# Selective-scan towers: gate inside step 0, interleaved preparation, seven of 32 products by GpSimd, D u terms in steps 25 and 27

**Trace summary.** How to read it: one execution, slowest core, us unless ns; L and a number is a source line. 1 busy time by engine, 2 the same in 40 slices (tenths; PEclk the granted TensorE clock), 3 DMA queues, 4 the chain that set the end, 5 groups by cost and what they waited for, 6 DMA issues and landing times. The chain is left out here.

```text
span 20593.3 us, 188123 instructions
## 1 busy us (share of the span) xinstructions
PE 17524.2 (85%) x54582; PEld 9774.3 (47%) x54582; DVE 17981.6 (87%) x12567; ACT 12731.8 (62%) x25437; POOL 16899.9 (82%) x9478
## 2 busy tenths in 40 slices
PE   6678888888888888888888888888888888888879
PEld 3344444444444444444444444444444444444446
DVE  5559999999999999999999999999999999999942
ACT  6646666666666666666666666666666666666621
POOL 5548888888888888888888888888888888888820
PEclk7789999999999999999999999999999999999989
DMA  1113333333333333333333333333333333333310
GB/s 57 46 54 103 100 102 102 100 103 102 100 103 101 101 102 101 100 102 102 101 102 102 101 101 102 100 101 103 100 102 103 98 103 102 101 102 102 100 37 4
DMA packets 950636, 1930.79 MB, mean 94 GB/s; under 512 B 119772, under 2 KB 136296, under 8 KB 949064
## 3 DMA queue, kind: packets, MB, share of 16 engines
q1 hardware_dynamic: 949608, 1918.75, 33.8%
HBM read 1902.09 MB, written 16.22 MB: 93 GB/s over the span
## 5 line engine op out<-in xcount | busy, mean ns | idle before, releaser
L455 POOL TENSOR_TENSOR tw_W<-tw_dtu,tw_Bs 128x864 f32<-128x864 f32 x6144 | 12272.7, 2018 | 957.5 <-DVE tw_E L678 735.3
L741 PE MATMUL tw_y<-tw_G,ident 128*128 128x512 f32 (+1 forms) x24576 | 10249.0, 544 | 1981.5 <-DVE tw_G L683 1265.1
L557 ACT ACTIVATE tw_E<-tw_dt,tw_A 128x288 f32<-128x288 f32 x17280 | 7743.8, 492 | 3305.5 <-DVE tw_G L683 3259.7
L678 DVE TENSOR_TENSOR_SCAN tw_E<-tw_E,tw_W 128x864 f32<-128x864 f32 x4608 | 9003.2, 1954 | 668.1 <-ACT tw_E L557 599.3
L741 PEld LDWEIGHTS tw_y<-tw_G,ident 128*128 128x128 f32 x24576 | 4468.1, 191 | 6879.2 <-issue 3495.2
L683 DVE TENSOR_TENSOR tw_G<-tw_E,tw_Cs 128x864 f32<-128x864 f32 x4608 | 4875.6, 1058 | 593.1 <-DVE tw_E L678 31.3
L464 POOL TENSOR_TENSOR tw_G<-tw_G,tw_Cs 128x864 f32<-128x864 f32 x1152 | 2318.8, 2013 | 994.1 <-DVE tw_G L676 986.4
L782 PE MATMUL tw_pairs<-tw_upad,tw_diag 128*128 128x288 f32 x9216 | 2467.0, 409 | 1.4 <-ACT tw_ucz L614 1.4
L676 DVE TENSOR_TENSOR_SCAN tw_G<-tw_E,tw_W 128x864 f32<-128x864 f32 x1152 | 2244.5, 1948 | 9.6 <-ACT tw_E L557 8.1
L782 PEld LDWEIGHTS tw_pairs<-tw_upad,tw_diag 128*128 128x128 f32 x9216 | 1742.8, 189 | 643.6 <-issue 4.8
L614 ACT ACTIVATE tw_ucz<-tw_pairs,tw_vecs 128x288 f32<-128x288 f32 x1152 | 576.3, 500 | 1878.1 <-PE tw_pairs L782 1878.1
(11 more groups left out here) (236 smaller groups left out, 11278.2 us busy)
## 6 DMA issues: line engine op xcount, KB each, us to landing
tw_Bs<-tw_kept SPq DMA_DIRECT2D x3072, 288.0 KB, 4.4
tw_Cs<-tw_kept SPq DMA_DIRECT2D x3072, 288.0 KB, 3.7
fm_Bs<-fm_kept SPq DMA_DIRECT2D x64, 288.0 KB, 4.3
fm_Cs<-fm_kept SPq DMA_DIRECT2D x64, 288.0 KB, 3.7
tw_w_in<-in_t_w_in SPq DMA_DIRECT2D x24, 576.0 KB, 4.8
tw_kept<-tw_dbc SPq DMA_DIRECT2D x384, 36.0 KB, 2.6
em_x<-in_xT SPq DMA_DIRECT2D x4, 1728.0 KB, 8.3
tw_w_out<-in_t_w_out SPq DMA_DIRECT2D x24, 288.0 KB, 4.0
```

Source lines behind the costliest of these rows:

```text
L455: pool.tensor_tensor(W[:, n % RING, :].rearrange("p (c t) -> p c t", c=ND3), dtu[blk % 2][:, d, :].rearrange("p (c t) -> p c t", c=ND3), B ...
L557: last = act.activation(decay(n)[:, chunk(c)], dt[blk % 2][:, d, chunk(c)], ACT.Exp, scale=A[:, d, c, n % NST:n % NST + 1])
L678: dve.tensor_tensor_scan(h, h, w, 0.0, ALU.mult, ALU.add).then_inc(s["H_done"], 1)
L741: last = pe.matmul(y[:, lo:hi], B.ident[:], G[:, n % RING, lo:hi], start=False, stop=(n == STEPS - 1), skip_group_check=True)
```

**Starting point.**

| what | value |
|---|---|
| time, median of 3 runs | 20599.8 us (20596.56 to 20601.42) |
| profiled execution | 20595.05 us, span 20593.3 us |
| VectorE busy | 17981.6 us (87%) |
| TensorE busy | 17524.2 us (85%) |
| GpSimd busy | 16899.9 us (82%) |
| ScalarE busy | 12731.8 us (62%) |
| scans, VectorE (L678 and L676) | 1.95 us each |
| product with C, VectorE (L683) | 1058 ns each, x4608 |
| product with C, GpSimd (L464) | 2013 ns each, x1152 |
| W, GpSimd (L455) | 2018 ns each, x6144 |

**Reference program.**

```python
def _ssm_dir(u, z, cw, cb, xw, dw, db, Al, Dv):
    uc = silu(_causal_conv(u, cw, cb))
    dbl = jnp.einsum('bld,ed->ble', uc, xw)
    dtr, Bm, Cm = (dbl[..., :R], dbl[..., R:R + N], dbl[..., R + N:])
    dt = softplus(jnp.einsum('blr,dr->bld', dtr, dw) + db)
    y = _selective_scan(uc, dt, -jnp.exp(Al), Bm, Cm, Dv)   # h = exp(dt A) h + dt u B;  y = C h + D u
    return y * silu(z)
# _layer: h = rms(hid + res); u, z = split(h @ in_proj.T)
#         out = (yf + flip(yb)) @ out_proj.T         with 384 channels, N = 16 states, two directions
```

**Modification.** GpSimd makes the products of seven steps (8, 12, 15, 17, 21, 23, 29) where it made six (6, 11, 16, 20, 23, 26). The gate comes between the scan and the product of step 0. The products of steps 18 and 26 come after the scans of 19 and 27. Convolutions alternate with u and z projections in slots 4 to 15; TensorE does all pieces of a slot ahead of that step's sum. The D u terms, which opened each direction's sum, follow the sums in slots 25 and 27. The diagonal matrices of the convolutions are made at other slots, and that of D at slot 31. In the diff the shared context is cut.

```diff
...
-    0: ["square", "scale"], 1: ["meansq", "kf0"], 2: ["o0", "xn"], 3: ["o1", "A"],
-    4: ["u0", "kf1"], 5: ["u1", "kf2"], 6: ["u2", "kb0"], 7: ["z0", "kb1"], 8: ["cf0", "kb2"], 9: ["z1"], 10: ["cf1"],
-    11: ["z2"], 12: ["cf2"], 13: ["cb0"], 14: ["cb1"], 15: ["cb2"], 17: ["silu"], 19: ["kD"],
+    0: ["square", "scale"], 1: ["meansq", "kf0"], 2: ["o0", "xn", "kb0"], 3: ["o1", "A"],
+    4: ["u0", "kf1"], 5: ["cf0", "kb1"], 6: ["u1", "kf2"], 7: ["cb0", "kb2"], 8: ["u2"], 9: ["cf1"], 10: ["z0"],
+    11: ["cb1"], 12: ["z1"], 13: ["cf2"], 14: ["z2"], 15: ["cb2"], 17: ["silu"],
...
-    28: ["qf"], 29: ["qb"], 31: ["A>"],
+    28: ["qf"], 29: ["qb"], 31: ["kD", "A>"],
...
+POOLED = (8, 12, 15, 17, 21, 23, 29)
...
 IN_TURN = [n for n in range(STEPS) if n not in SPARES]
-POOLED = (6, 11, 16, 20, 23, 26)
+SKIPS = (25, 27)
+DUE = {n: [] for n in range(STEPS)}
+for _n in range(STEPS):
+    if _n not in POOLED:
+        DUE[_n + 1 if _n + 1 in SPARES else _n].append(_n)
...
+CONVS = [name for name in PAIRED if name[0] == "c"]
...
 def towers(nc, B, p, depth):
...
-            "scale", "kf0", "kf1", "kf2", "kb0", "kb1", "kb2", "kD", "A", "A>", "square", "meansq", "xn",
-            "u0", "u1", "u2", "z0", "z1", "z2", "cf0", "cf1", "cf2", "cb0", "cb1", "cb2", "silu", "xf", "xb",
+            "scale", "kf0", "kb0", "kf1", "kb1", "kf2", "kb2", "kD", "A", "A>", "square", "meansq", "xn",
+            "u0", "cf0", "u1", "cb0", "u2", "cf1", "z0", "cb1", "z1", "cf2", "z2", "cb2", "silu", "xf", "xb",
...
         def way(name):
...
-                    if q == 7 and blk == NB - 2 and lay < depth - 1:
+                    if q == 11 and blk == NB - 2 and lay < depth - 1:
...
                 elif name == "kD":
...
-                    wait(pool, s["sum_done"], STEPS * (b - 1) + NST + 1)
+                    wait(pool, s["sum_done"], STEPS * (b - 1) + SKIPS[1] + 1)
...
                 elif last_window(b):
...
                 elif n == SPARES[0]:
+                    act.wait_ge(s["z_done"], 3 * b + 6)
                     act.wait_ge(s["conv_done"], 6 * b + 12)
...
                 elif name[0] == "c":
...
-                    act.wait_ge(s["conv_full"], 6 * b + 3 * d + c + 1)
+                    act.wait_ge(s["conv_full"], 6 * b + CONVS.index(name) + 1)
...
-                        wait(act, s["sum_done"], STEPS * (b - 2) + NST * d + 1)
+                        wait(act, s["sum_done"], STEPS * (b - 2) + SKIPS[d] + 1)
...
                     dve.tensor_tensor_scan(out, h, w, 0.0, ALU.mult, ALU.add).then_inc(s["H_done"], 1)
-                    return
-                dve.tensor_tensor_scan(h, h, w, 0.0, ALU.mult, ALU.add).then_inc(s["H_done"], 1)
+                else:
+                    dve.tensor_tensor_scan(h, h, w, 0.0, ALU.mult, ALU.add).then_inc(s["H_done"], 1)
+                if n == 0 and not first_window(it):
+                    gate(it - 1, blk + NB - 1)
+                for k in DUE[n]:
+                    weigh(it, k)
+
+            def weigh(it, n):
+                g, q = STEPS * it + n, n // GROUP
...
                 if n % GROUP == 0 or n - 1 in POOLED:
...
                                   decay(n).rearrange("p (c t) -> p c t", c=ND3),
                                   Cs[:, q % RING, n % GROUP, :].unsqueeze(1).broadcast_to([128, ND3, TN]),
                                   ALU.mult).then_inc(s["G_done"], 1)
-                if n == 0 and not first_window(it):
-                    gate(it - 1, blk + NB - 1)
...
             def gate(b, blk):
...
             def sum_up(b, lay, blk, n):
-                d = n // NST
-                if n % NST == 0:
-                    if d == 0:
-                        wait(pe, s["yz_done"], b)
-                    pe.wait_ge(s["D_diag"], lay + 1)
-                    for c in range(ND3):
-                        lo = c * TN
-                        while lo < (c + 1) * TN:
-                            hi = min((c + 1) * TN, (lo // BANK + 1) * BANK)
-                            pe.matmul(y[:, lo:hi], diagD[:, d * ND3 + c, :], ucz[blk % 2][:, d, lo:hi],
-                                      start=(d == 0 and lo % BANK == 0), stop=False, skip_group_check=True)
-                            lo = hi
+                if n == 0:
+                    wait(pe, s["yz_done"], b)
                 pe.wait_ge(*product(b, n))
                 for lo in range(0, WD, BANK):
                     hi = min(lo + BANK, WD)
-                    last = pe.matmul(y[:, lo:hi], B.ident[:], G[:, n % RING, lo:hi], start=False,
+                    last = pe.matmul(y[:, lo:hi], B.ident[:], G[:, n % RING, lo:hi], start=(n == 0),
...
                 last.then_inc(s["sum_done"], 1)
+
+            def skip_term(lay, blk, d):
+                pe.wait_ge(s["D_diag"], lay + 1)
+                for c in range(ND3):
+                    lo = c * TN
+                    while lo < (c + 1) * TN:
+                        hi = min((c + 1) * TN, (lo // BANK + 1) * BANK)
+                        pe.matmul(y[:, lo:hi], diagD[:, d * ND3 + c, :], ucz[blk % 2][:, d, lo:hi],
+                                  start=False, stop=False, skip_group_check=True)
+                        lo = hi
...
             def project(m, b, lay_b, blk):
...
                 elif name[0] == "c":
...
-                    pe.wait_ge(s["conv_diag"], lay * 6 + 3 * d + c + 1)
-                    to = claim_pair(name, blk, "conv_done", 6 * b + 3 * d + c + 1)
+                    pe.wait_ge(s["conv_diag"], lay * 6 + CONVS.index(name) + 1)
+                    to = claim_pair(name, blk, "conv_done", 6 * b + CONVS.index(name) + 1)
...
                     if n + 2 in SPARES:
...
                     here = [at for at in pieces(n, it, lay, blk) if mine(at[0])]
-                    for at in here[:1]:
+                    for at in here:
...
                         sum_up(it, lay, blk, n - 1)
                     elif not first_window(it):
                         sum_up(it - 1, lay, blk + NB - 1, STEPS - 1)
-                    for at in here[1:]:
-                        piece(*at)
+                    if n in SKIPS:
+                        skip_term(lay, blk, SKIPS.index(n))
```

**After the run.** Run time went down by 3.3%.

The changed kernel takes 19920.86 us (median of 4 runs, 19909.87 to 19927.94) against 20599.66 us: a ratio of 0.9671, 95% interval 0.9656 to 0.9685, 679 us less. Its profiled execution spans 19920.8 us.

What follows compares the result with a forecast made beforehand. The prediction took VectorE to set the pace in the towers, at 95.75 us a window. Savings of 1.19 + 2.5 = 3.7 us a window, times 191, gave 20600 - 705 = 19895 us, between 19780 and 20130.

Steps and rivals of the forecast that it cites:

- The waiting: VectorE's waits for ScalarE's exponentials in each window: earlier inputs for ScalarE remove 2.5 of 3.13 us, 0.6 stays.
- The seventh product: One more product per window handed to GpSimd: 3.05 - 1.86 = 1.19 us less on VectorE's path.
- VectorE's order: Gate ahead of a product: nearly no cost or gain; two scans in a row at steps 18 and 26.
- The sum: Per window, 1.19 us of product plus 2.5 us of waiting: 3.7 us, times 191 about 705 us less.
- The way to slower: Late GpSimd products hold back TensorE's in-order convolutions: 6.2 us more a window, 21785 us; chance of slower 0.05.

**Why the total was right and its parts were not.**

The forecast was 19895 us (19780 to 20130), 705 us less; measured were 19921 us and 679 us less. That the total holds is in part luck. In each of the tower's 192 windows (one block of one layer, 32 steps) the waiting shrank by 1.1 us less than forecast, and VectorE's new order, which the sum put at nothing, took 1.0 us of work away.

**What caused the outcome.** The rearranged preparation: convolutions alternating with u and z projections, all of a slot's pieces ahead of its sum on TensorE, the D terms (TensorE's D u products) out of the opening of each direction, with the making of the diagonal matrices moved along. Alone, with six products by GpSimd and VectorE's old order, it took 19962 us against 20597, 635 of the 679 us. It works through ScalarE, which copies each prepared piece and makes the exponentials in one sequence. In the kernel before, ScalarE stood in front of pieces that TensorE brought late, the next exponential came late, and VectorE idled two times a window, 1.47 us ahead of step 17 and 1.66 us ahead of step 24. With the preparation alone VectorE's waiting for exponentials fell from 599 to 31 us over the whole kernel. Which of the rearrangements frees which step is argued from the timeline (the alternation for step 17, the pieces ahead of the sum for step 24) and was not tried one by one.

**The waiting: 2.5 of 3.13 us were to go, 0.6 to stay.** The mechanism, earlier inputs for ScalarE, was right, and for the preparation alone the size was even too small: 3.0 us went. The forecast gave TensorE's convolutions as what ScalarE waits for. That fits the wait ahead of step 17; ahead of step 24 it was a piece of the dt projection that TensorE did behind a sum. In the changed kernel only 1.37 us went and 1.76 us stayed. The forecast had not asked what the other two parts would do to the waits.

**The seventh product: 1.19 us off VectorE's path.** The work went, the time did not follow. On top of the new preparation, with the old order, GpSimd's seven steps made the kernel slower, 20025 against 19962 us. They save a product and bring new waits: 1.61 us a window against 0.48. Only with the new order do they pay, 19921 against 20037 us with the old six, and that is half of 1.19 x 191 = 227 us.

**VectorE's order: the gate's new place at nearly no cost or gain, the two scans in a row counted for the waiting alone.** Missed too. A product starts 2.07 us after its own scan and other work 1.87 us after one, so the order hides 0.2 us in five places of a window (behind the scans of steps 0, 18, 19, 26 and 27), 1.0 us. With the old order put back alone the changed kernel took 104 us more, not 191, because the order takes part of its gain back as waits.

**The sum.** Forecast: 1.19 + 2.5 = 3.7 us a window. Measured: 3.48 us. Read from the traces its parts are 1.19 us for the product, 1.0 us for the unforeseen order and 1.37 us of waiting, 3.56 us by their sum. The shorter work and the longer waits largely cancel: all that lies beside the preparation adds 41 us.

**What took it back.** In the changed kernel TensorE stands without work for about 2.7 us behind slot 17. In 23 of 31 windows its granted clock then falls to 0.5, the sums there run slow, the x projections come late, and ScalarE and VectorE follow. Putting the first direction's D terms into that gap kept the clock at 1.0 there and gave 19748 us, 173 us less than the changed kernel. GpSimd's seven steps with a late product of step 17, and VectorE's delayed product of step 18, each open such a gap. With the product of step 17 given back to VectorE it was 2.95 us and the kernel took 20182 us; with the seven products and VectorE's old order it was 2.74 us. With neither, in the preparation alone, it was about 1.5 us, and the clock fell there in 1 of 31 windows.

**The way to slower: TensorE in order, held up by pooled products that come late, 21785 us.** The time did not come near it. A late product of GpSimd does end TensorE's gap behind slot 17, but what then comes late are the x projections, not the convolutions, and it costs a part of the gain only. With the old preparation, too, the seven products and the new order brought 208 us of the 418 us that they save on VectorE (2.19 us in 191 windows); what caused the waits there was not tried.

**What to carry to other kernels.**

An engine that copies other engines' pieces between the steps of a chain was late here as soon as one piece stood behind unrelated work in its producer's order; rearranging that producer was worth 635 us, and cutting work on the busiest engine only 41 us on top. Before work is moved off an engine that looks like the limit, count where its next wait would come from, and try the parts in pairs, since two that lose alone may win together. Work that may be done at any time in a window, such as the D terms, is best put where its engine would otherwise stand still and another engine waits for what comes next: the same matmuls in another gap were worth 173 us.

**What the runs showed of the hardware.**

With a TensorE gap of 2.73 us in a stretch that is otherwise dense the granted clock read 0.50 afterwards, which is the lower of its two levels, 1.2 of 2.4 GHz. In the changed kernel the clock fell behind slot 17 in 23 of 31 windows, after gaps of 1.98 to 2.76 us, most of them 2.73; in the other eight, with gaps of 1.97 to 2.73 us, it stayed at 1.00. With the D terms in the gap, which left 1.18 us, it stayed at 1.00 in all 31. The two sums behind the gap took 4.86 us where the clock fell and 3.19 us where it stayed. The Trainium skill, page "TensorE: Matmul & The Clock Gate", section "What's actually happening", describes the lower level as the default and says that activity releases the throttle; the trace agrees, with 0.50 after the gap and 1.00 again in the stretch behind the two slow sums.

Two VectorE instructions in a row overlap by about 0.1 us when the second does not need the first's result (scan to scan 1.87 us for a scan of 1.95 us), and stand about 0.1 us apart when it does (2.07 us from a scan to its own product).
